# Three feed-forward products moved among the expert units, one root for both tiles in the state layer, and the phase layer's sums made in PSUM

**Profiler page.** The page is one execution under the profiler, slowest core; times in us unless marked ns, Lnnn a source line. Parts: engine busy times, 40 slices in busy tenths (PEclk is TensorE's granted clock), DMA queues, the critical chain, the costliest instruction groups (busy, mean ns, idle before and its releaser), DMA issues.

```text
span 279.7 us, 3647 instructions; the slowest of 8 cores (276.3 to 279.7 us)
## 1 busy us (share of the span) xinstructions
PE 233.6 (84%) x1252; PEld 181.0 (65%) x1252; DVE 200.6 (72%) x609; ACT 114.6 (41%) x204; POOL 74.7 (27%) x78
## 2 busy tenths in 40 slices
PE   3898989999899979999989976892689969975644
PEld 2666767777688868888868855891535854353443
DVE  4789978967248662666753678477979599889895
ACT  2253434666422232233231282844287134691211
POOL 0000000300193399000399500002330000439450
PEclk9999999999999997999999997996569997995959
DMA  6999200000040000000000000000000000000001
GB/s 143 284 322 359 98 0 2 1 1 2 0 169 0 2 0 0 2 1 2 0 0 0 2 0 1 0 4 0 0 1 0 2 1 0 0 0 0 0 2 39
DMA packets 2035, 10.09 MB, mean 36 GB/s; under 512 B 352, under 2 KB 736, under 8 KB 1504
## 3 DMA queue, kind: packets, MB, share of 16 engines
q1 hardware_dynamic: 2016, 9.86, 11.0%
HBM read 9.59 MB, written 0.26 MB: 35 GB/s over the span
## 4 chain that ended last, share of the span: by engine, by line
PE 59%; DVE 24%; ACT 7%; POOL 3%; issue 3%; DMA 2%; SPq 0%; DVEq 0%; POOLq 0%
PE bank L730 10%; PE bank L719 5%; PE bank L717 5%; PE bank L718 4%; PE bank L445 3%; PE bank L1545 3%; DMA W<-pack_dram 2%; PE bank L515 2%; PE bank L509 2%; PE bank L1089 2%; PE bank L299 2%; PE bank L472 2%; PE bank L500 2%; POOL SR L1035 1%; DVE STAT L595 1%
## 5 line engine op out<-in xcount | busy, mean ns | idle before, releaser
L946 DVE TENSOR_TENSOR SR<-SR,bank 128x512 f32<-128x512 f32 x32 | 22.0, 687 | 38.2 <-ACT SR L860 35.2
L860 ACT ACTIVATE SR<-bank 128x512 f32<-128x512 f32 x32 | 19.1, 598 | 61.2 <-PE bank L719 58.7
L730 PEld LDWEIGHTS bank<-W,SR 128*128 128x128 f32 x256 | 33.5, 196 | 3.1 <-issue 1.2
L730 PE MATMUL bank<-W,SR 128*128 128x128 f32 x256 | 34.3, 279 | 0.0
L717 PE MATMUL bank<-xl,w12h 128*128 128x512 f32 x64 | 28.2, 441 | 1.9 <-POOL w12l L1000 1.9
L1000 POOL TENSOR_TENSOR w12l<-W,w12h 128x1024 fp32r<-128x1024 f32 x4 | 9.4, 2372 | 73.0 <-ACT w12h L543 50.2
L719 PE MATMUL bank<-xh,w12h 128*128 128x512 f32 x64 | 25.8, 403 | 0.0
L718 PE MATMUL bank<-xh,w12l 128*128 128x512 f32 x64 | 25.2, 394 | 0.0
L873 DVE SCALAR_TENSOR_TENSOR TOK<-bank,ROUTE,TOK 128x128 f32<-128x128 f32 x64 | 18.0, 343 | 3.2 <-PE bank L730 3.0
L445 PEld LDWEIGHTS bank<-W,SR 128*128 128x128 f32 x96 | 11.7, 141 | 9.8 <-issue 7.2
L445 PE MATMUL bank<-W,SR 128*128 128x128 f32 x96 | 14.5, 273 | 1.2 <-DVE SR L670 1.2
(11 more groups left out here) (402 smaller groups left out, 583.5 us busy)
## 6 DMA issues: line engine op xcount, KB each, us to landing
W<-pack_dram SPq DMA_DIRECT2D x1, 3072.0 KB, 24.7
W<-pack_dram SPq DMA_DIRECT2D x1, 1546.5 KB, 17.5
TOK<-ints_dram SPq DMA_DIRECT2D x1, 1152.0 KB, 6.3
TOK<-tok_dram SPq DMA_DIRECT2D x1, 1024.0 KB, 11.6
W<-pack_dram SPq DMA_DIRECT2D x1, 581.5 KB, 6.8
TOK<-tok_dram SPq DMA_DIRECT2D x2, 256.0 KB, 5.1
TOK<-tok_dram SPq DMA_DIRECT2D x1, 512.0 KB, 9.3
SIN<-phase_dram SPq DMA_DIRECT2D x1, 512.0 KB, 12.4
```

Of the source, the lines that this page charges most:

```text
L730: p = pe.matmul(blk(bank[6 + m % 2], i), blk(gt[k % 3], i), w("w3", 256 * (m % E) + 128 * c, 256 * (m % E) + 128 * c + 128), start=(c == 0 ...
L860: act.activation(sil[c], bank[2 + 2 * c][:], ACT.Silu).then_inc(act_done, step(ma, f"sil.{k}"))
L946: dve.tensor_tensor(gt[k % 3], sil[c], bank[3 + 2 * c][:], ALU.mult).then_inc(dve_done, step(md, f"gated.{k}"))
```

**Old kernel.**

- median of 2 runs: 281.51 us (281.49 to 281.54)
- the profiled execution: 281.54 us, span of its slowest core 279.7 us (cores 276.3 to 279.7)
- busy, share of the span: PE 84%, PEld 65%, DVE 72%, ACT 41%, POOL 27%
- chain that ended last: PE 59%, DVE 24%, ACT 7%, POOL 3%
- granted TensorE clock, 8 cores: 0.926 to 0.939
- core 6, 190 to 200 us: PE busy 5.75 us, DVE 8.04 us, clock 0.55
- core 6, 200 to 210 us: PE busy 6.73 us, DVE 8.16 us, clock 0.60
- core 6, 210 to 220 us: PE busy 9.45 us, DVE 8.33 us, clock 1.00
- core 6, 250 to 260 us: PE busy 4.88 us, DVE 9.38 us, clock 0.66

**Task.**

```python
# layer 0: gradient step on two small matrices, and 8 experts (top 2, computed densely)
h12 = einsum('btd,ehd->bteh', x, w12); hidden = silu(h1) * h2
y = sum(total_probs[..., None] * einsum('bteh,edh->bted', hidden, w3), axis=-2)
# layer 1: linear attention (elu + 1 features); layers 1 and 2 share this feed-forward (hidden 384, integer weights / 127)
KV = einsum('bnd,bne->bde', K, V); context = (Q @ KV) / (Q @ K.sum()) ; out = context @ Wo.T + bo
ffn = (silu(x @ wg.T) * (x @ wu.T)) @ wd.T
# layer 2, "state": two norms in a row, a 3-tap mix, gates, a scan over the positions
h = layernorm(layernorm(x)) * g + b ; mixed = conv3(h)
u, x_state, decay, select = tanh(..), tanh(..), sigmoid(..), sigmoid(..)   # four products of mixed
state = decay * state + (1 - decay) * x_state
out = (g * (select * state @ Wso + bso) + (1 - g) * u) @ Wout + bout
# layer 3, "phase": running sums weighted by cos and sin, a blend, a norm; feed-forward with fp4 blocks
pos_ret = pos_cos * cumsum(pos_cos * v) + pos_sin * cumsum(pos_sin * v)
kv_ret  = key_cos * cumsum(..cos..) + key_sin * cumsum(..sin..)            # key phase = pi * tanh(x @ Wk)
blended = w0 * pos_ret + w1 * kv_ret / sqrt(cumsum(gates))
```

**Modification.**

- Linear layer: tile 0's three gate/up products (`gu0.0`, `gu1.0`, `gu2.0`) are issued among the last expert units, ahead of the last down product; two of the three SiLUs and products with the up half (`fs`, `fh`) run there too. The linear layer starts with the down products, and tile 1's three products stand earlier among its steps.
- State layer: one chain of roots for both tiles, after tile 1's attention update, in place of one for each. The feed-forward products of this layer stand later on all three engines.
- Phase layer: cosine and sine parts are not added on VectorE; TensorE adds them in PSUM with twice the matmuls. The position part (`rc`, `rs`, `pos`, `pw`) comes earlier. The two absolute values move from VectorE to ScalarE.

The tables of counted steps change to match. The core of the diff:

```diff
@@ experts_tensor
+            def up(c, after):
+                gate, at_ = 2 + 2 * (c % 2), 128 * c
+                pe.wait_ge(dve_done, done(md, after))
+                for to, a in ((bank[gate], at_), (bank[gate + 1], at_ + FH)):
+                    pe.matmul(to[:], FW[:, a:a + 128], xlow[0][:], start=True, stop=False)
+                    m = pe.matmul(to[:], FW[:, a:a + 128], xhigh[0][:], start=False, stop=True)
+                m.then_inc(pe_done, step(mp, f"gu{c}.0"))
...
-                if k >= 2:
+                if k >= 30:
+                    pe.wait_ge(dve_done, done(md, f"fh{k - 30}.0"))
+                elif k >= 2:
                     pe.wait_ge(dve_done, done(md, f"gated.{k - 2}"))
...
-                if k >= 2:
+                if 2 <= k < 30:
                     down(k - 2)
-            down(sets[-2])
-            down(sets[-1])
+                if k == 29:
+                    up(0, "gated.28")
+                    down(28)
+                    up(1, "gated.29")
+                elif k >= 30:
+                    down(k - 1)
+            up(2, "gated.30")
+            down(31)
@@ experts_scalar, experts_vector: after unit 29
+                if k == 29:
+                    for c in range(2):
+                        act.wait_ge(pe_done, done(mp, f"gu{c}.0"))
+                        act.activation(fsil[c], bank[2 + 2 * c][:], ACT.Silu, scale=1.0 / 127.0).then_inc(act_done, step(ma, f"fs{c}.0"))
...
+                if k == 29:
+                    for c in range(2):
+                        dve.wait_ge(act_done, done(ma, f"fs{c}.0"))
+                        dve.scalar_tensor_tensor(fh[1][0][c], bank[3 + 2 * c][:], 1.0 / 127.0 ** 2, fsil[c], ALU.mult, ALU.mult)\
+                           .then_inc(dve_done, step(md, f"fh{c}.0"))
@@ linear_tensor
-            up(0, 0)
-            pe.wait_ge(dve_done, done(ad, "comb.15"))
-            up(1, 0)
+            for c in range(2):
+                ffn_down(pe, ap, ad, 1, 0, c, bank[4], c == 0, False)
...
-            up(2, 0)
-            pe.wait_ge(dve_done, done(ad, "kvb.0"))
-            for c in range(2):
-                ffn_down(pe, ap, ad, 1, 0, c, bank[3], c == 0, False)
+            ffn_down(pe, ap, ad, 1, 0, 2, bank[4], False, True)
             up(0, 1)
+            pe.wait_ge(dve_done, done(ad, "xd.0"))
+            up(1, 1)
...
             m.then_inc(pe_done, step(ap, "m"))
-            ffn_down(pe, ap, ad, 1, 0, 2, bank[3], False, True)
+            up(2, 1)
...
             context(0)
-            up(1, 1)
             ffn_down(pe, ap, ad, 1, 1, 0, bank[0], True, False)
-            up(2, 1)
@@ linear_scalar
+            act.wait_ge(pe_done, done(mp, "gu2.0"))
+            act.wait_ge(dve_done, done(md, "fh0.0"))
+            act.activation(fsil[0], bank[2][:], ACT.Silu, scale=1.0 / 127.0).then_inc(act_done, step(aa, "fs2.0"))
             query(0)
             features(0)
-            ffn_scalar(act, ap, aa, ad, 1, 0, 0)
-            ffn_scalar(act, ap, aa, ad, 1, 1, 0)
...
-            for c, t in ((2, 0), (0, 1), (1, 1), (2, 1)):
-                ffn_scalar(act, ap, aa, ad, 1, c, t)
+            for c in range(3):
+                ffn_scalar(act, ap, aa, ad, 1, c, 1)
@@ linear_vector (state_norm is gone)
-            state_norm(dve, ad, 0)
+            dve.wait_ge(dve_done, done(ad, "x.0"))
+            statistics_of(dve, ad, "s0bn", 0)
             update(1)
             context(1)
+            dve.wait_ge(dve_done, done(ad, "x.1"))
+            statistics_of(dve, ad, "sbn", 1)
+            for _ in spread_steps(dve, ad, "s", slice(0, 8), mean_of[:, 0:8], None):
...
+            for _ in root_steps(dve, ad, "s", q, r, 16):
...
@@ space_tensor
-            turned(0)
-            pe.wait_ge(dve_done, done(bd, "low.0"))
-            up(0, 0)
-            up(1, 0)
             for t in range(2):
...
+            turned(0)
             states(0)
             project(0)
+            turned(1)
             states(1)
-            pe.wait_ge(dve_done, done(bd, "fh0.0"))
-            turned(1)
+            pe.wait_ge(dve_done, done(bd, "low.0"))
+            up(0, 0)
             project(1)
             pe.wait_ge(dve_done, done(bd, "low.1"))
+            up(1, 0)
             state_out(0)
             up(2, 0)
             up(0, 1)
@@ space_vector
-            low_half(0)
-            normalise(dve, bd, "h.0", 0, XHT[0], mean_t(0), r2_t(0))
-            state_norm(dve, bd, 1)
-            normalise(dve, bd, "h.1", 1, XHT[1], mean_t(1), r2_t(1))
-            gated(0, 0)
+            dve.wait_ge(pool_done, done(wl, "clip"))
+            for t in range(2):
+                normalise(dve, bd, f"h.{t}", t, XHT[t], mean_t(t), r2_t(t))
             taps(0)
             taps(1)
+            low_half(0)
             scan(0)
-            gated(1, 0)
             low_half(1)
             rest(0)
             scan(1)
+            gated(0, 0)
             rest(1)
+            gated(1, 0)
             gate(0)
             gated(2, 0)
@@ phase_tensor
+            def part_of(to, terms, name, last):
+                pe.wait_ge(dve_done, done(cd, name))
+                for i in range(4):
+                    m = pe.matmul(half_bank(to, i), blk(terms, i), IWO[:], start=(not last and i % 2 == 0), stop=(last and i % 2 == 1))
+                return m
...
             gate_up(1)
+            part_of(PB, rc3, "rc", False)
+            part_of(PB, rs3, "rs", True).then_inc(pe_done, step(cp, "pos"))
...
-            pe.wait_ge(dve_done, done(cd, "ksum"))
-            for i in range(4):
-                m = pe.matmul(half_bank(KB, i), blk(ksum3, i), IWO[:], start=True, stop=True)
...
-                m = pe.matmul(half_bank(PB, i), blk(pos3, i), IWO[:], start=True, stop=True)
-            m.then_inc(pe_done, step(cp, "pos"))
+            part_of(KB, tc3, "tc", False)
+            part_of(KB, ts3, "ts", True).then_inc(pe_done, step(cp, "ret"))
@@ phase_scalar
+            def absolute(t):
+                act.wait_ge(act_done, done(ca, f"th.{t}"))
+                count(act.activation(ab3[t], th3[t], ACT.Abs), f"abs.{t}")
...
                 count(act.activation(fs3[i % 2][:, 0:QH], GB[i % 2][0][:, 0:QH], ACT.Silu), f"fs{i}")
-            act.wait_ge(pe_done, done(cp, "pos"))
...
+                if i == 1:
+                    act.wait_ge(pe_done, done(cp, "pos"))
+                    act.wait_ge(dve_done, done(cd, "w0"))
+                    for j in range(4):
+                        m = act.activation(pw4[:, j, :], half_bank(PB, j), ACT.Copy, scale=w0c[:, j:j + 1])
@@ phase_vector
-            absolute(0)
...
-            absolute(1)
+            product(rc3, AC[:], cos(1), ALU.mult, "rc", (dve_done, done(cd, "AC")))
+            product(rs3, AS, sin(1), ALU.mult, "rs", (dve_done, done(cd, "AS")))
...
-            product(rc3, AC[:], cos(1), ALU.mult, "rc", (dve_done, done(cd, "AC")))
-            product(ksum3, tc3, ts3, ALU.add, "ksum", (dve_done, done(cd, "ts")))
-            product(rs3, AS, sin(1), ALU.mult, "rs", (dve_done, done(cd, "AS")))
             gated(2)
-            product(pos3, rc3, rs3, ALU.add, "pos", (dve_done, done(cd, "rs")))
             gated(3)
```

More of the change, by code:

```diff
@@ L107 @@
         "n0p0 n0y1 gated.21 comb.9 n0a1 n0s1 n0y2 gated.22 xn.0 gated.23 comb.10 gated.24 gated.25 xa.1 "
[2 rows of a table removed]
[2 rows of a table added]
     "ap": (
[2 rows of a table removed]
[1 row of a table added]
     "aa": (
[1 row of a table removed]
-        "sin cos "),
[1 row of a table added]
     "ad": (
[4 rows of a table removed]
[3 rows of a table added]
     "bp": (
[1 row of a table removed]
[1 row of a table added]
         "down2.0 y.1 gu1.1 out.0 gu2.1 ou.1 down0.1 down1.1 out.1 down2.1 "),
     "ba": (
[2 rows of a table removed]
[2 rows of a table added]
     "bd": (
[3 rows of a table removed]
[2 rows of a table added]
     "bl": (
@@ L141 @@
         "n1m2 n1sq n1mean n1q n1y0 n1h1 n1a0 n1h2 n1s0 n1p0 n1y1 n1a1 n1s1 n1y2 xn.1 hx_amax hx_scale "
-        "hx_recip hx_nudge hx_v hx_exp hx_magic hx_sum hx_round ac as abs.0 w.0 ac.1 as.1 w.1 gstart gcum AC "
[3 rows of a table removed]
[4 rows of a table added]
     "cl": (
@@ L1076, in ffn_up @@
             base = (layer - 1) * 3 * FH + 128 * c
-            if n >= 2:
+            if n >= (5 if layer == 1 else 2):
                 pe.wait_ge(dve_done, done(V, f"fh{(n - 2) % 3}.{(n - 2) // 3}"))
@@ L1086, in ffn_down @@
             base = (layer - 1) * 3 * FH + 2 * FH
-            pe.wait_ge(dve_done, done(V, f"fh{c}.{t}"))
+            pe.wait_ge(dve_done, done(md if layer == 1 and t == 0 and c < 2 else V, f"fh{c}.{t}"))
             for i in range(4):
@@ L1096, in ffn_scalar @@
             act.wait_ge(pe_done, done(P, f"gu{c}.{t}"))
-            if n >= 2:
+            if layer == 1 and n < 5:
+                act.wait_ge(dve_done, done(md, "fh1.0") if n == 3 else done(V, "fh2.0"))
+            elif n >= 2:
                 act.wait_ge(dve_done, done(V, f"fh{(n - 2) % 3}.{(n - 2) // 3}"))
```

(86 more changed lines are left out.)

**Estimate beforehand.** The prediction took three stages as bound differently, with TensorE dense at the experts' end and full from 215.54 us in the state layer. Its sum was 281.5 - 1.7 + 0.3 = 280.1 us, range 276.3 to 282.8.

**Outcome.** The kernel now needs 1.2% more time.

| | before | changed |
|---|---|---|
| median of the runs | 286.89 us (281.29 to 288.53, 12 runs) | 284.77 us (282.51 to 286.59, 14 runs) |
| ratio, changed to before | | 1.0121, 95% interval 1.0080 to 1.0162 |
| the profiled execution | 281.54 us, span 279.7 | 282.51 us, span 280.7 |
| granted TensorE clock, 8 cores | 0.926 to 0.939 | 0.897 to 0.962 |

By the ratio the changed kernel is 1.2% slower. The number needs one remark: it sets runs of the changed kernel at 283.6 to 286.6 us against the three runs of the kernel before at 281.3 to 281.5 us, while the other nine of that kernel, at 285.8 to 288.5, were left out as disturbed. Over all its twelve executions the kernel before has the higher median, 286.89 us, and the three that the ratio rests on are at the low end of the 281.1 to 285.0 us in which nearly all of its later executions fell.

The account below looks back on a forecast made before the run.

Parts of the forecast that it names:

- strongest way to the other side: Waits between units 29 and 31 cost 1 us more; TensorE's full stretch in the state layer starts 1.5 us later: 284 us.
- the gain of the root chain: Linear to state layer: with tile 0's root chain gone, tile 1's normalised state is ready some 5 us earlier.
- the sign of the phase layer: Phase layer: the 1.58 us ScalarE weighting leaves the chain, but VectorE runs about 0.6 us later: plus 0.3 us.
- Three products ahead of the last expert sum: End of the experts: three gate/up products delay the last expert result and everything behind it by 2.8 us.
- Most of it lost again behind the scans: State layer: feed-forward products run beside the scans, their VectorE halves behind the second scan; 1.5 to 2 us gain remains.
- -1.7: Gain to TensorE's full stretch in the state layer, whose product at 215.54 us was put at 213.5 to 214.

**Why the prediction was wrong.**

**The outcome.** 280.1 us with a range of 276.3 to 282.8 was forecast, and 284.77 us was measured, 1.2% slower than three executions of the kernel before at 281.3 to 281.5 us (the other nine of that kernel took 285.8 to 288.5). The main cause is TensorE's clock: in every one of the 14 executions at least two cores, always in pairs (0 and 1, 2 and 3, 4 and 5, 6 and 7), had a mean clock of 0.89 to 0.90 and ended at 279 to 285 us, while the cores at 0.95 or more ended at 272 to 277. The profiled execution shows what it is: from about 179.5 us on cores 4 and 5 are granted 0.81 in each stretch where the others have 1.00, and the time from the last expert sum to the end is 114.3 us on them and 107.2 us on the others (106.6 to 107.3). That is 7.1 us, on the cores that set the time. The other 13 executions have no trace, but the means of their low cores, 0.892 to 0.904, are those of cores 4 and 5 here, 0.897 and 0.898. The kernel before, with no such core in its trace, needs 113.0 us there, and its last expert sum starts earlier, by 2.0 us in the median over cores in this trace and by 2.5 us with the three products moved alone: 1.3 and 2.0 to 2.5 us are about the 3.3 by which 284.8 stands above 281.5. In later runs, where no core fell to that level in ten executions, the same changed kernel took 278.5 and 278.6 us, inside the range, with ratios of 0.987 (0.979 to 0.994) and 0.984 (0.980 to 0.988).

The Trainium skill, "TensorE: Matmul & The Clock Gate", section "Seeing it yourself", tells of a limit on peak current that takes a die to 13/16 of its clock once three of its cores run dense matmuls. The level agrees with the 0.81 here. The extent does not: cores 4 and 5 had it while 6 and 7 of their die stayed at 1.00, and all eight cores had kept TensorE busy for 132.6 to 133.4 of the 140 us from 20 to 160 us at a mean clock of 0.99 to 1.00 before it came; the measurement decides. What sets it off, and whether the change makes it more frequent, stays open: beside those 14 executions the clocks of the kernel before were recorded only once, in one that did not have it, and no kernel was made to bring the level on. Its nine executions at 285.8 to 288.5 us would fit the same level (an estimate: 281.5 and up to 7.1 us more), but their clocks are not on record.

**The step that failed.** The prediction priced all products as the trace of before has them and put a change of TensorE's clock at nothing, without a reason. What the runs showed in its place is 0.81 where 1.00 was taken for granted, 7.1 us on the cores that set the time. Its strongest way to the other side, 284 us, was built from waits alone, with TensorE's full stretch in the state layer starting 1.5 us later; at an equal clock that layer ended 0.3 us earlier, the delay of 2.8 us counted in. So the 284.8 us is near that rival's number for another reason. Two smaller terms were off as well, the gain of the root chain and the sign of the phase layer; they follow in order.

**Three products ahead of the last expert sum: a delay of 2.8 us, and paid back in the linear layer.** Right. With these three products moved alone the last expert sum started 2.5 us later, the stretch to both normalised states was 2.4 us shorter, and the kernel took 0.9986 (0.9960 to 1.0011) of the time before. A ScalarE table load of 1.28 us left the chain, as forecast, and tile 1's later products waited on VectorE for 1.04 us around the key-value product.

**One root chain for both tiles, tile 1's normalised state 5 us earlier.** The mechanism was right, the size too large. From the last expert sum to both normalised states the time fell from 38.1 to 32.2 us, 5.9 us, of which the delay ahead of it must be taken (2.8 us forecast, 2.5 measured with the three products alone): some 3.1 us, not 5. Of these, 0.8 lie ahead of tile 1's attention update and 2.2 behind it, where 9.1 us became 6.9. The forecast left out that tile 0's normalising now stands behind the common root too: the eight steps of both tiles take 3.13 us there, where tile 1's four took 1.04.

**Most of it lost again behind the scans.** Right, and of about the forecast size. The first two feed-forward products of the state layer were to run beside the scans, with their VectorE halves behind the second scan. They do, the third product waited 1.23 us for the first half, and the stretch from that scan to the last feed-forward half grew from 9.3 to 12.7 us. The stretch up to the scan's end fell from 13.4 to 12.8, so 2.8 us were lost, for 3 to 3.5 forecast. At the end of the state layer 1.5 to 2 us were to be left; 60.8 us became 57.7, less 2.8: 0.3 us. With the state layer's part alone the kernel gained nothing (0.9994, 0.9954 to 1.0034).

**Phase layer 0.3 us slower.** Wrong in sign, and this is where the changed kernel gains at an equal clock. The prediction saw that the weighting on ScalarE left the chain and that VectorE would be later. It missed that the eight products of the position part, issued earlier, fall into the 5.16 us for which TensorE stood idle before the third gate product, and leave 1.65 us of it. Its clock then stays at 1.00 where it fell to 0.50, the third and fourth gate products take 2.65 us in place of 5.05 (six of eight cores; 4.0 and 4.6 on the others), and the first to the fourth gated product 3.75 us in place of 6.17. With those products put back behind the key part, and with them their weighting, the kernel took 285.16 us against 278.61: TensorE idle for 5.1 us, the gate products at half clock again. Of the 6.6 us, 2.4 are that clock; the other 4.2 come from the later sums and weighting.

So at an equal clock the sum was -0.3 us to the end of the state layer and -2.5 us in the phase layer (51.9 to 49.4 us), and on cores where the kernel before has one more half-clock stretch another 1 to 2 us; -1.7 and +0.3 were forecast. That the 278.5 us of the later runs lie inside the range is luck: one term was too large, the other had the wrong sign. The level of 0.81 then hid it.

**What to carry to other kernels.**

Read the clock of every core before the time of the slowest: a kernel on eight cores is judged by its worst pair, and a level that comes and goes from one set of runs to the next is larger than what such a change brings. Work that is off the chain has a price or a yield through the clock: products put into an idle stretch of TensorE of 5.2 us, ahead of two more gate products, made those 2.4 us shorter. A wait removed ahead of a stretch in which another engine is full moves only the idle time; before a root chain is merged, look for what had been hidden in its shadow.

**What the runs showed of the hardware.**

TensorE's granted clock has a third level beside 0.50 (1.2 GHz) and 1.00 (2.4 GHz). At 0.81, 24 down products took 3.20 us for 2.68 and a group of eight 1.07 for 0.89. In the profiled execution it began on two cores of a die within the linear layer, 4 to 5 us after their clock had come back from 0.50 to 1.00, and held to the end, with the half level in between around stretches where TensorE was less busy. In the first runs all 14 executions of the changed kernel (one of them traced) had cores at means of 0.89 to 0.90, two to eight of them, in the later ones none of ten. The later sets are not free of low clocks for every kernel: one of the ten executions with the state part alone had cores 4 and 5 at 0.885 and 0.891 (285.55 us) and another cores 0 to 3 at 0.78 to 0.84 (307.61 us), and one of the kernel before had cores 6 and 7 at 0.84 (297.82 us). They have only these means, no trace, so the level is not shown for them.

ScalarE's absolute value beside a tanh and a GELU brought no table load of its own (eight in the kernel before, eight with the phase part alone): the step took 0.6 us, where VectorE's bit mask had taken 0.40 us and, beside a GpSimd operation, 1.27 us.
